# One pool of eight PSUM banks, and the first norm's transposed columns made from the second's times a ratio per token

### What does this kernel compute?

```python
x = x + gnn(layernorm(x), adj)        # masked attention, 4 heads
x = x + ffn(layernorm(x))

def gnn(x, mask):                     # per batch
    q, k, v = split_heads(x @ Wq), split_heads(x @ Wk), split_heads(x @ Wv)
    sim = einsum('bhid,bhjd->bhij', q, k) * scale
    sim = where(mask, sim, -max)
    out = einsum('bhij,bhjd->bhid', softmax(sim), v)
    return merge_heads(out) @ Wo + bo

def ffn(x):                           # x is already layernorm(...)
    y = (x - mean(x)) / sqrt(var(x) + 1e-5)
    a = (y * ln_g + ln_b) @ attn_w.T + attn_b + x
    h = gelu(a @ fc1_w[e].T + fc1_b[e])
    y = h @ fc2_w[e].T + fc2_b[e]
    return gelu(y @ next_w.T + next_b)
```

### What does the change do?

All eight banks form one pool: a list, BANK_ORDER, names the bank of every user in the order of TensorE's list, and a user waits for the bank's previous user to be read. The orders of all engines are new. y is no longer normalised in rows and transposed. The quotient of its root and n's is made per token, broadcast along a row and transposed (four 128x128 transposes per batch), taken to SBUF by ScalarE, and VectorE multiplies the transposed n in PSUM with it; the bias that ScalarE added is added where the product is joined. The first q and k products run their hi hi and lo hi passes before they wait for the low part of x. The warming matmuls ahead of the work are 15 and 2 in place of 19 and 5. Tokens lie on the partitions as (p t) and not (t p), so that a partition's rows of x and of adj are contiguous in HBM; the mask is read with a stride of four bytes for it.

```diff
-WARM_UP = 19
+WARM_UP = 15
...
+BANK_ORDER = [
+    0, 1, 2, 3, 4, 5, 6, 7, 0, 1, 2, 3, 4, 6, 7, 0, 1, 2, 3, 6, 5, 7, 4, 0, 3, 1, 6, 2, 4, 5,
...
 PE_ORDER = [
-    ('xT', 0, 0), ('warm', 0, 0), ('warm', 0, 0), ('warm', 0, 0), ('xT', 0, 1), ('warm', 0, 0),
-    ('warm', 0, 0), ('qk', 0, 0), ('qk', 0, 2), ('scores', 0, 0), ('qk', 0, 3), ('scores', 0, 1),
-    ('v', 0, 0), ('scores', 0, 2), ('turn', 0, 0), ('turn', 0, 1), ('xT', 1, 0), ('scores', 0, 3),
-    ('turn', 0, 2), ('v', 0, 1), ('scores', 0, 4), ('turn', 0, 3), ('xT', 1, 1), ('scores', 0, 5),
...
+    ('xT', 0, 0), ('warm', 0, 0), ('xT', 0, 1), ('warm', 0, 0), ('qk', 0, 0), ('qk', 0, 2),
+    ('qk', 0, 3), ('scores', 0, 0), ('scores', 0, 1), ('scores', 0, 2), ('v', 0, 0), ('scores', 0, 3),
+    ('xT', 1, 0), ('xT', 1, 1), ('v', 0, 1), ('scores', 0, 4), ('turn', 0, 0), ('turn', 0, 1),
+    ('scores', 0, 5), ('turn', 0, 2), ('qk', 1, 0), ('turn', 0, 3), ('turn', 0, 4), ('turn', 0, 5),
...
 POOL_ORDER = [
-    ('roots1', 0, 0), ('roots1', 0, 1), ('masks', 0, 0), ('roots1', 1, 0), ('divide', 0, 0), ('divide', 0, 1),
...
+    ('roots1', 0, 0), ('roots1', 0, 1), ('roots1', 1, 0), ('masks', 0, 0), ('roots1', 1, 1), ('masks', 1, 0),
+    ('divide', 0, 0), ('divide', 0, 1), ('divide', 0, 2), ('fc1', 0, 0), ('divide', 0, 3), ('divide', 0, 4),
...
-        score_ps = [bank(f"score_ps{i}") for i in range(2)]
-        pT_ps = [bank(f"pT_ps{i}") for i in range(2)]
-        o_ps = bank("o_ps")
-        work_ps = [bank(f"work_ps{i}") for i in range(WORK_BANKS)]
-
-        fc2_ps = [score_ps, pT_ps]
+        banks = [bank(f"bank{i}") for i in range(BANKS)]
...
         def bank_free(kind, b, j):
 
-            before = WORK.index((kind, b, j)) - WORK_BANKS
-            return (bank_read(*WORK[before]),) if before >= 0 else ()
+            before = taken_before[kind, b, j]
+            if before is None:
+                return ()
+            if before[0] == "nT":
+                return bank_read(*before), (yT_done, at(DC, before[1], before[2]))
+            return (bank_read(*before),)
...
-            x_d = x.rearrange("b (t p) d -> b p t d", p=P)
-            adj_d = adj.rearrange("b (t p) k -> b p t k", p=P)
-            out_d = out.rearrange("b (t p) d -> b p t d", p=P)
+            x_d = x.rearrange("b (p t) d -> b p t d", t=QT)
+            adj_d = adj.rearrange("b (p t) k -> b p t k", t=QT)
+            out_d = out.rearrange("b (p t) d -> b p t d", t=QT)
...
-            def y_transposes(b, c):
-                transposes(take_bank("yT", b, c), normed, c, b, y_done, yT_ready)
+            def ratio_rows(b, j):
+                ps = take_bank("ratio", b, 0)
+                for t in range(QT):
+                    if t % HALF == 0:
+                        pe.wait_ge(ratio_done, at(2, b, t // HALF))
+                    last = nc.tensor.transpose(ps[:, t * P:(t + 1) * P], quotient[:, b, t:t + 1].broadcast_to([P, P]), ident[:])
+                last.then_inc(ratio_ready, 1)
...
-                pe.wait_ge(wqkv_lo_done, 1)
+                pe.wait_ge(wqkv_hi_done, 1)
                 for u in range(2):
-                    half = slice(u * HALF * P, (u + 1) * HALF * P)
+                    pe.wait_ge(xT_hi_done, at(2, 0, u))
+                    passes(u, (1, 0), wqkv_hi, xT_hi, opens=True)
+                    if u == 0:
+                        pe.wait_ge(wqkv_lo_done, 1)
+                    passes(u, (1, 0), wqkv_lo, xT_hi)
                     pe.wait_ge(xT_lo_done, at(2, 0, u))
                     for j in (1, 0):
...
+                        last = passes(u, (j,), wqkv_hi, xT_lo, closes=True)
...
-            def yT_take(b, c):
-                act.wait_ge(yT_ready, at(DC, b, c))
...
-                A(yT[:, c, :], bank_of("yT", b, c)[:], ACT.Identity, bias=shift_col[:, c:c + 1]).then_inc(yT_done, 1)
+            def ratio_take(b, j):
+                act.wait_ge(ratio_ready, b + 1)
...
+                copy(ratio[:], bank_of("ratio", b, 0)[:], ratio_taken)
...
-            def normalise_y(b, u):
-                dve.wait_ge(y_rstd_done, at(2, b, u))
...
-                scale_rows(b, u, LN2, normed, 0, y_done)
+            def ratios(b, u):
+
+                dve.wait_ge(n_rstd_done, at(2, b, u))
                 dve.wait_ge(y_rstd_done, at(2, b, u))
...
+                for t in range(HALF * u, HALF * (u + 1)):
+                    y_root, n_root = (rstd[:, 2 * b + LN2, part, t:t + 1] for part in range(2))
+                    last = V.tensor_scalar(quotient[:, b, t:t + 1], var_eps[:, 2 * b + LN2, 1, t:t + 1], n_root, y_root,
+                                           ALU.mult, ALU.mult)
+                last.then_inc(ratio_done, 1)
...
+            def y_take(b, c):
+                dve.wait_ge(nT_hi_done, at(DC, b, c))
+                dve.wait_ge(ratio_taken, b + 1)
...
+                V.tensor_tensor(yT[:, c, :], bank_of("nT", b, c)[:], ratio[:], ALU.mult).then_inc(yT_done, 1)
...
-                V.tensor_tensor(a_whole[:, c, :], bank_of("attn", b, c)[:], yT[:, c, :],
-                                ALU.add).then_inc(a_whole_done, 1)
+                if b == 0:
+                    dve.wait_ge(shift_made, 1)
+                V.scalar_tensor_tensor(a_whole[:, c, :], bank_of("attn", b, c)[:], shift_col[:, c:c + 1], yT[:, c, :],
+                                       ALU.add, ALU.add).then_inc(a_whole_done, 1)
...
-                    G.tensor_scalar(mask[:, b, t, :], adj_u8[:, b, t, :], -1.0, -MASKED, ALU.add,
+                    G.tensor_scalar(mask[:, b, t, :].rearrange("p (s k) -> p s k", s=QT),
+                                    adj_u8[:, b, t, :].rearrange("p (k s) -> p s k", s=QT), -1.0, -MASKED, ALU.add,
                                     ALU.mult).then_inc(mask_done, 1)
```

More of the change, by code:

```diff
@@ new lines @@
+BANK_ORDER = [
[5 rows of a table added]
+]
+PE_ORDER = [
+    ('xT', 0, 0), ('warm', 0, 0), ('xT', 0, 1), ('warm', 0, 0), ('qk', 0, 0), ('qk', 0, 2),
+    ('qk', 0, 3), ('scores', 0, 0), ('scores', 0, 1), ('scores', 0, 2), ('v', 0, 0), ('scores', 0, 3),
+    ('xT', 1, 0), ('xT', 1, 1), ('v', 0, 1), ('scores', 0, 4), ('turn', 0, 0), ('turn', 0, 1),
+    ('scores', 0, 5), ('turn', 0, 2), ('qk', 1, 0), ('turn', 0, 3), ('turn', 0, 4), ('turn', 0, 5),
+    ('turn', 0, 6), ('qk', 1, 1), ('scores', 0, 6), ('scores', 0, 7), ('turn', 0, 7), ('values', 0, 0),
+    ('values', 0, 1), ('turn', 0, 8), ('turn', 0, 9), ('turn', 0, 10), ('scores', 1, 0), ('scores', 1, 1),
+    ('qk', 1, 2), ('turn', 0, 11), ('turn', 0, 12), ('turn', 0, 13), ('turn', 0, 14), ('qk', 1, 3),
+    ('scores', 1, 2), ('scores', 1, 3), ('turn', 0, 15), ('values', 0, 2), ('values', 0, 3), ('turn', 1, 0),
+    ('v', 1, 0), ('turn', 1, 1), ('turn', 1, 2), ('turn', 1, 3), ('scores', 1, 4), ('wo', 0, 0),
+    ('wo', 0, 1), ('turn', 1, 4), ('v', 1, 1), ('turn', 1, 5), ('scores', 1, 5), ('turn', 1, 6),
+    ('scores', 1, 6), ('shift', 0, 0), ('scores', 1, 7), ('ratio', 0, 0), ('turn', 1, 7), ('nT', 0, 0),
+    ('nT', 0, 1), ('values', 1, 0), ('attn', 0, 0), ('attn', 0, 1), ('values', 1, 1), ('turn', 1, 8),
+    ('turn', 1, 9), ('turn', 1, 10), ('turn', 1, 11), ('turn', 1, 12), ('fc1', 0, 0), ('fc1', 0, 1),
+    ('fc1', 0, 2), ('turn', 1, 13), ('turn', 1, 14), ('turn', 1, 15), ('fc1', 0, 3), ('values', 1, 2),
[10 rows of a table added]
+    ('next', 1, 0), ('next', 1, 1), ('next', 1, 2), ('next', 1, 3), ('nextb', 1, 0), ('nextb', 1, 1),
+    ('nextb', 1, 2), ('nextb', 1, 3),
@@ L65 @@
 ]
 ACT_ORDER = [
[L67 to L88, removed]
@@ L89 @@
-    ('y2', 1, 0), ('z', 0, 3), ('y2', 1, 1), ('z', 1, 0), ('z', 1, 1), ('z', 1, 2),
-    ('z', 1, 3),
+    ('wqkv', 0, 0), ('x', 0, 0), ('x', 0, 1), ('wqkv', 0, 1), ('wqkv', 0, 2), ('q', 0, 0),
+    ('k', 0, 0), ('q', 0, 1), ('wsq', 0, 0), ('exp', 0, 0), ('k', 0, 1), ('wattn', 0, 0),
+    ('exp', 0, 1), ('exp', 0, 2), ('v', 0, 0), ('exp', 0, 3), ('exp', 0, 4), ('x', 1, 0),
+    ('exp', 0, 5), ('x', 1, 1), ('v', 0, 1), ('bnext', 0, 0), ('split', 0, 0), ('exp', 0, 6),
+    ('split', 0, 1), ('split', 0, 2), ('exp', 0, 7), ('split', 0, 3), ('split', 0, 4), ('split', 0, 5),
@@ new lines @@
+    ('split', 0, 6), ('exp', 0, 8), ('exp', 0, 9), ('q', 1, 0), ('exp', 0, 10), ('split', 0, 7),
+    ('k', 1, 0), ('exp', 0, 11), ('exp', 0, 12), ('second', 0, 0), ('exp', 0, 13), ('second', 0, 1),
+    ('split', 0, 8), ('split', 0, 9), ('exp', 0, 14), ('exp', 0, 15), ('split', 0, 10), ('exp', 1, 0),
+    ('exp', 1, 1), ('split', 0, 11), ('split', 0, 12), ('o', 0, 0), ('split', 0, 13), ('split', 0, 14),
+    ('exp', 1, 2), ('exp', 1, 3), ('wsq', 0, 2), ('k', 1, 1), ('split', 0, 15), ('exp', 1, 4),
@@ new lines @@
+    ('q', 1, 1), ('second', 0, 2), ('exp', 1, 5), ('second', 0, 3), ('split', 1, 0), ('o', 0, 1),
+    ('v', 1, 0), ('split', 1, 1), ('split', 1, 2), ('exp', 1, 6), ('exp', 1, 7), ('split', 1, 3),
+    ('exp', 1, 8), ('split', 1, 4), ('exp', 1, 9), ('split', 1, 5), ('v', 1, 1), ('split', 1, 6),
```

(132 more changed lines are left out.)

52 lines of the change are left out of this document (17 added, 35 removed), and 40 rows, old and new, of tables (ACT_ORDER, BANK_ORDER, DVE_ORDER, PE_ORDER).

### Where does the old version spend its time?

How to read it: one execution, slowest core, us unless ns; L and a number is a source line. 1 busy time by engine, 2 the same in 40 slices (tenths; PEclk the granted TensorE clock), 3 DMA queues, 4 the chain that set the end, 5 groups by cost and what they waited for, 6 DMA issues and landing times.

```text
span 148.3 us, 2444 instructions; the slowest of 8 cores (147.4 to 148.3 us)
## 1 busy us (share of the span) xinstructions
PE 141.2 (95%) x796; PEld 110.5 (74%) x796; DVE 106.4 (72%) x272; ACT 95.2 (64%) x190; POOL 66.1 (45%) x85
## 2 busy tenths in 40 slices
PE   6999989899999999997999999999999999999991
PEld 2368567568767667895788888898888888888891
DVE  0777989999989988999999737838867281305163
ACT  3063769997799788627697997571654594247151
POOL 3308059484996995528035999993500000000000
PEclk9999999999999999999999999999999999999998
DMA  4799380000000007300000000000000000101104
GB/s 139 170 267 288 56 256 0 0 0 2 0 7 0 0 2 174 109 4 0 0 0 0 4 0 0 0 2 2 4 0 0 0 0 4 35 0 35 35 11 166
DMA packets 6510, 6.58 MB, mean 44 GB/s; under 512 B 481, under 2 KB 6242, under 8 KB 6498
## 3 DMA queue, kind: packets, MB, share of 16 engines
q1 hardware_dynamic: 6498, 6.43, 15.4%
HBM read 5.38 MB, written 1.05 MB: 43 GB/s over the span
## 4 chain that ended last, share of the span: by engine, by line
PE 71%; DVE 12%; DMA 6%; issue 5%; ACT 3%; SPq 2%; DVEq 0%
PE work_ps L422 26%; PE pT_ps L598 7%; PE score_ps L598 7%; PE pT_ps L542 7%; DMA x_rows<-in_x 6%; PE o_ps L556 6%; PE score_ps L531 6%; PE o_ps L557 5%; PE work_ps L615 3%; PE work_ps L439 2%; DVE probs L905 2%; DVE stats L823 2%; PE work_ps L618 1%; ACT pT_hi L651 1%; DVE qk L813 1%
## 5 line engine op out<-in xcount | busy, mean ns | idle before, releaser
L1045 POOL TENSOR_SCALAR probs<-probs,inv_total 128x512 f32<-128x512 f32 x32 | 22.2, 705 | 19.1 <-DVE inv_total L913 19.1
L695 ACT ACTIVATE probs<-probs,shift 128x512 f32<-128x512 f32 x32 | 23.0, 720 | 1.8 <-DVE shift L905 1.7
L813 DVE TENSOR_TENSOR pT_lo<-pT_ps,pT_hi 128x512 fp32r<-128x512 f32 x32 | 21.1, 681 | 4.1 <-ACT pT_hi L651 3.9
L813 DVE TENSOR_TENSOR wqkv_split<-hid,qk 128x512 fp32r<-128x512 f32 x16 | 12.7, 800 | 13.1 <-ACT qk L651 13.0
L905 DVE CUSTOM_DVE_ANT_0 probs<-score_ps,mask 128x512 f32<-128x512 f32 x32 | 21.1, 681 | 1.4 <-POOL mask L1038 0.7
L651 ACT ACTIVATE pT_hi<-pT_ps 128x512 fp32r<-128x512 f32 x32 | 18.4, 594 | 5.7 <-PE pT_ps L542 5.6
L542 PEld LDWEIGHTS pT_ps<-ident,probs 128*128 128x128 f32 x128 | 14.1, 140 | 6.2 <-issue 3.8
L542 PE MATMUL pT_ps<-ident,probs 128*128 128x128 f32 x128 | 18.2, 278 | 0.5 <-DVE pT_lo L813 0.3
L531 PE MATMUL score_ps<-qk 64*128 64x512 f32 x96 | 15.4, 425 | 1.4 <-DVE shift L905 1.1
L766 ACT ACTIVATE hid<-work_ps,cols 128x512 f32<-128x512 f32 x16 | 11.0, 685 | 5.4 <-PE work_ps L422 5.0
L1013 POOL TENSOR_TENSOR rstd<-var_eps,minus_half 128x2 f32<-128x2 f32 x12 | 8.9, 756 | 12.2 <-DVE var_eps L833 8.0
(11 more groups left out here) (111 smaller groups left out, 327.5 us busy)
## 6 DMA issues: line engine op xcount, KB each, us to landing
...
```

The costliest lines, as they stand in the source:

```text
L695: A(probs[:, i, :], probs[:, i, :], ACT.Exp, bias=shift[:, i:i + 1], scale=-1.0, accum_out=total[:, i:i + 1]).then_inc(exp_done, 1)
L813: V.tensor_tensor(dst, src, f32(hi), ALU.subtract).then_inc(done, 1)
L1045: G.tensor_scalar(probs[:, i, :], probs[:, i, :], inv_total[:, i:i + 1], 1.0, ALU.mult, ALU.mult).then_inc(probs_done["pool"], 1)
```

### What were the times without the change?

| what | value |
| --- | --- |
| time, median of 3 runs | 150.07 us (149.94 to 150.28) |
| profiled execution, its own time | 150.06 us |
| its span on the slowest core (core 2) | 148.3 us |
| spans of the eight cores | 147.4 to 148.3 us |
| PE (TensorE matmul) busy | 141.2 us, 95% |
| PEld (weight load) busy | 110.5 us, 74% |
| DVE (VectorE) busy | 106.4 us, 72% |
| ACT (ScalarE) busy | 95.2 us, 64% |
| POOL (GpSimd) busy | 66.1 us, 45% |
| granted TensorE clock | 0.996 to 1.000 |
| chain that ended last, by engine | PE 71%, DVE 12%, DMA 6%, issue 5%, ACT 3% |

### What was predicted before the run?

Bound by start-up and VectorE's gating of scores until about 30 us, then by TensorE. Sum: 150.1 - 0.7 - 0.5 - 0.9 - 0.2 = 147.8 us; predicted 147.9 us, between 146.3 and 150.2 us.

### Faster or slower?

Faster: a run takes 2.5% less time than it did.

The changed kernel takes 146.31 and 146.22 us where the kernel before takes 150.0 us (149.77 to 150.28, 4 runs); the ratio is 0.975, with a 95% interval of 0.972 to 0.978.

The account below looks back on a forecast made before the run.

Parts of the forecast that it names:

- the term of 0.5 us for TensorE's idle time between 20 and 30 us: From 20 to 30 us TensorE idles 1.5 us beside a full VectorE; more banks return only part, 0.5 us.
- 0.5 and 0.2: 0.5 us of idle time back from 20 to 30 us; between 40 and 70 us free banks may return 0.2.
- The start: q and k begin at 10.41 us; high-part passes first let them begin one VectorE split sooner, 0.7 us gained.
- the strided masks: GpSimd makes batch 1's masks with strided reads ahead of the first division; part of the 3 us loss risk.
- The ratio: Steady stage: sixteen y transposes become eight, so 0.9 us leaves TensorE where it is full.
- The tail: The stretch after the last product was forecast as unchanged.
- The risk named, bunched splits and 151.0 us: Around 25 to 60 us TensorE waits for values and transposes, losing 3 us: 151.0 us; slower had chance 0.18.

### Why was the prediction right in its direction and wrong in its size?

The forecast was 147.9 us, a gain of 2.2 (its own sum gives 147.8); the gain is 3.7 us, and the median of 146.31 and 146.22 us lies just below the lower bound of 146.3.

**The main cause.** TensorE starts its last matmul at 139.8 and not at 144.5 us (medians of eight cores), because new orders keep it supplied, and these orders need the pool. Neither half does it alone. With the eight banks pooled in the old orders the kernel took 0.998 of the old time (0.994 to 1.002), and the last matmul came at 144.6 us. With the old division put back over the attention stages of the new orders, and two of VectorE's steps moved so that it runs, it took 211.4 us, with 41 us of waits for banks. Of the 4.7 us, the first products of q and k give 1.0 (13.35 to 12.31 us), TensorE's idle time from 14 us on 1.8 (2.64 to 0.87 us), and eight fewer transposes, at 0.11 us each, 0.9. About 1.0 us more, an estimate, comes from runs of scores: a pair of scores that stands alone takes 0.90 us up to the next group, three in one run 2.28 us, so each joint saves 0.2 us, and the sixteen pairs make eleven runs where they made sixteen. Of the 4.7 us, 0.6 is lost again behind the last matmul, and 0.4 because the slowest core lies further behind the median one (144.6 against 143.75 us, before 148.3 against 147.9); it is the core whose clock fell for 3 us.

**The step that failed: the term of 0.5 us for TensorE's idle time between 20 and 30 us.** The forecast said that VectorE's work stays, "So I expect only part of this back, 0.5 us", and so took a full VectorE to mean that TensorE must go on waiting. VectorE stayed full (5.00 of 5.00 in both windows), yet TensorE's idle time there fell from 1.46 to 0.16 us (1.3 to 0.2 in the median), 1.1 to 1.3 us and not 0.5. VectorE being full limits how much it reads; it does not say that TensorE has nothing else to run. Three pairs of scores now run before 18 us, and in these ten TensorE runs only two pairs where it ran four; the first two q and k products of batch 1 went into that time, from 26.2 and 29.3 us, where the first of them came at 31.1 us before. Including the other waits, 0.7 us had been put down (0.5 and 0.2), and 1.8 was measured. The 1.0 us of the joined scores had no term at all.

**The start: near in size, for a reason that held only in the new orders.** The term was 0.7 us, and the first products came 1.0 us sooner. Put into the old kernel alone, the earlier start brought nothing (1.000 of its time, 0.996 to 1.005; the last matmul at 144.9 us against 144.55), since the first scores then waited 0.4 to 1.2 us for VectorE. Taken out of the changed kernel it moved the first output product by 0.7 us and the last matmul by 0.9. The forecast added it as if it were independent.

**The layout: missed.** No term stood for the new order of tokens. With it undone the last matmul came 0.8 us later: the second load of the adjacency is issued 2 us later and GpSimd's masks then fall onto VectorE's norm, which takes 2.27 in place of 1.38 us, and TensorE waits for it, 0.3 to 1.0 us on seven of the eight cores. The forecast saw the strided masks only as a risk; they cost the same, 617 ns after and 618 before.

**The ratio: the transposes right, the rest missed.** 0.9 us was forecast for eight transposes, and four take 0.44 us. With the y columns transposed again, two cores at a granted clock of 1.00 needed 2.0 us more from the first output product to the last matmul; 1.1 of it was a wait behind VectorE's four row norms of 1.38 us. Part of that is where the variant puts them, so between 0.9 and 2.0 us is what the ratio is worth.

**The tail: forecast unchanged, 0.6 us worse.** Four closing products come together at the end, and four GELUs (1.46 us) and four additions (1.50 us) queue behind them.

**The risk named, bunched splits and 151.0 us,** did not come: on the slowest core TensorE shows two waits of 0.3 us from 15 us on.

What stays open: the parts undone one at a time (start 0.9, layout 0.8, ratio 0.9 to 2.0 us at the last matmul) leave 1.0 to 2.1 of the 4.7 us for the pool with its orders as such. They overlap in the same stretch, and the new orders on the old banks could be run only with other changes, so this share is an estimate. Nor was the kernel run with the old division and orders made for it, together with the new start, layout and ratio; how much of the gain that would bring without the pool is not shown.
